# A block of a perceiver on eight cores: the filler products between the second-half pieces of refinement step 0 are left out

**Profiler page.** One profiled execution on the slowest core, in us unless ns is written; L12 is line 12 of the kernel. 1 busy time (PEld: TensorE's weight loads), 2 busy tenths in 40 slices (PEclk: granted clock), 3 DMA queues, 4 the chain that ended last, 5 costly groups with the idle time before them and its releaser, 6 DMA issues. The chain is left out here.

```text
span 281.0 us, 5575 instructions; the slowest of 8 cores (274.8 to 281.0 us)
## 1 busy us (share of the span) xinstructions
PE 237.3 (84%) x2486; PEld 123.5 (44%) x2486; DVE 70.8 (25%) x248; ACT 20.5 (7%) x41; POOL 21.7 (8%) x39
## 2 busy tenths in 40 slices
PE   6699848998954839999987765899999999999972
PEld 2699615435522312222321212235863686368830
DVE  3105671015555130200200000242024202420226
ACT  1105030000301000000000000000000000005002
POOL 7000003005200110000000000010001000120000
PEclk9998875989996598989985999599999999998985
DMA  7999999999999999999999999458878877999912
GB/s 178 306 295 331 342 332 344 349 323 355 328 327 320 327 348 300 327 340 332 339 342 339 327 310 321 175 160 241 243 231 264 244 257 180 304 353 273 343 73 75
DMA packets 20806, 80.77 MB, mean 287 GB/s; under 512 B 2712, under 2 KB 3368, under 8 KB 18736
## 3 DMA queue, kind: packets, MB, share of 16 engines
q1 hardware_dynamic: 20204, 80.16, 88.1%
q10 hardware_dynamic: 580, 0.27, 0.3%
HBM read 79.90 MB, written 0.52 MB: 286 GB/s over the span
## 5 line engine op out<-in xcount | busy, mean ns | idle before, releaser
L971 PE MATMUL ps<-mem 128*4 128x256 f32 (+1 forms) x1192 | 66.4, 366 | 11.1 <-DMA mem<-in_ffn_w_dram 11.1
L990 PE MATMUL ps<-mem 128*4 128x512 f32 (+1 forms) x512 | 63.7, 630 | 3.2 <-DVE mem L683 2.4
L971 PEld LDWEIGHTS ps<-mem 128*4 128x4 f32 x1192 | 44.1, 88 | 32.1 <-DMA mem<-in_ffn_w_dram 21.3
L990 PEld LDWEIGHTS ps<-mem 128*4 128x4 f32 (+1 forms) x512 | 17.3, 89 | 41.5 <-issue 39.9
L405 POOL TENSOR_TENSOR mem<-mem 128x4 f32<-128x4 f32 (+1 forms) x9 | 7.3, 813 | 202.1 <-DVE mem L670 153.3
L722 DVE STREAM_TRANSPOSE mem<-ps 128x128 f32<-128x128 f32 x12 | 3.8, 314 | 69.6 <-PE ps L971 69.5
L704 DVE STREAM_TRANSPOSE mem<-ps 128x256 f32<-128x256 f32 x16 | 7.2, 450 | 49.0 <-PE ps L990 48.8
L869 PE MATMUL ps<-mem 128*128 128x512 f32 x32 | 17.5, 716 | 0.8 <-DVE mem L618 0.8
L951 PE MATMUL ps<-mem 128*128 128x512 f32 x32 | 17.1, 661 | 0.0
L821 PE MATMUL ps<-mem 128*128 128x128 f32 x128 | 16.5, 298 | 0.3 <-DMA mem<-in_WqT_dram 0.3
L821 PEld LDWEIGHTS ps<-mem 128*128 128x128 f32 x128 | 16.3, 213 | 0.5 <-issue 0.5
(11 more groups left out here) (157 smaller groups left out, 147.4 us busy)
## 6 DMA issues: line engine op xcount, KB each, us to landing
mem<-in_ffn_w_dram SPq DMA_DIRECT2D x103, 512.0 KB, 17.8
mem<-in_WqT_dram SPq DMA_DIRECT2D x4, 1024.0 KB, 15.6
mem<-in_WoT_dram SPq DMA_DIRECT2D x4, 1024.0 KB, 28.8
mem<-in_agg_w_dram SPq DMA_DIRECT2D x4, 1024.0 KB, 22.4
mem<-in_gate_w_dram SPq DMA_DIRECT2D x8, 512.0 KB, 14.4
mem<-in_bc_w_dram SPq DMA_DIRECT2D x8, 512.0 KB, 19.3
mem<-in_WkT_dram SPq DMA_DIRECT2D x1, 1024.0 KB, 8.4
mem<-in_WvT_dram SPq DMA_DIRECT2D x1, 1024.0 KB, 22.8
```

The lines of the kernel that those rows point to most:

```text
L971: last = nc.tensor.matmul(out[32 * n:32 * n + NB, :], hidT[i][:, at, :], piece_of(step, h)[:, n * W4 + cols.start:n * W4 + cols.stop], sta ...
L990: last = nc.tensor.matmul(hid_bank(step, i)[32 * j:32 * j + through, :], tT[:, k, 0:through], piece_of(step, h)[:, j % 2 * H4:(j % 2 + 1) ...
```

**Starting point.**

| what | value |
|---|---|
| time, median of 3 runs (lowest to highest) | 286.13 us (282.55 to 287.78) |
| the profiled execution's own time | 283.09 us |
| its span, slowest core (core 3) | 281.0 us |
| spans of cores 0 to 7 | 278.8, 275.6, 277.8, 281.0, 277.5, 274.8, 276.3, 277.5 us |
| granted TensorE clock at 178 to 180 us, cores 0 to 7 | 1.00, 1.00, 1.00, 0.50, 1.00, 1.00, 1.00, 1.00 |
| TensorE busy on core 3, 190 to 250 us | 60.0 of 60.0 us |
| DMA share on core 3, 160 to 165 us; 190 to 200 us | 1.01; 0.81 |

**Reference program.**

```python
x_norm = layer_norm(x, in_gamma, in_beta)
thought = x_norm[:, -1, :] @ agg_w + agg_b                 # (batch, 1024)
for _ in range(K_STEPS):                                   # 4 steps, the same weights
    t = layer_norm(thought, pn_gamma, pn_beta)
    t = gelu(t @ d1_w + d1_b)                              # (batch, 4096)
    thought = thought + (t @ d2_w + d2_b)
broadcast = (thought @ bc_w + bc_b)[:, None, :]
gate = sigmoid(x @ gate_w + gate_b)
out = layer_norm(x + gate * broadcast, out_gamma, out_beta)
```

**Change tried.** The function `keep_busy` and its two calls are taken out. No other instruction, wait or load differs.

```diff
-            def keep_busy():
-
-                nc.tensor.matmul(TURN[0:32, 0:W4], ones, hid, start=True, stop=True)
 
             def rows_product(k, bank_of, turned, weights):
...
                         pe.wait_ge(st_in, 4 + step)
                         sum_features(squares)
-                    if step == 0 and h >= D2 + PER:
-                        keep_busy()
...
                     if h == split_from:
                         d2_product(h, row_bank[:, P:W4], slice(P, W4), False, False).then_inc(used, 1)
-                    if step == 0 and h < HALVES - 1:
-                        keep_busy()
                 last.then_inc(rows_half, 1)
```

**Predicted.** Loads set the pace where the change acts, so only half clock behind the last landing costs time. The median of 286.1 us plus 1.4 gives 287.5 us, 8 times in 10 between 284.2 and 291.0.

**After the run.** Run time went up by 1.3%.

Without the fillers the kernel takes 288.22 us (median of 6 runs, 286.87 to 289.44) against 286.19 us (median of 6 runs beside it): a ratio of 1.0133, 95% interval 1.0074 to 1.0191, the same by the bound of 2%. The forecast was 287.5 us, between 284.2 and 291.0. On the chip of the experiments the same pair of kernels gave 1.0037, interval 0.9987 to 1.0088.

The account below looks back on a forecast made before the run.

Parts of the forecast that it names:

- the 1.4 us added: Whole kernel: growth of the slowest core, 0.7 us in an execution like the profiled one, up to 2.9 elsewhere; 1.4 taken.
- Fillers sit in idle time, so leaving them out saves nothing: End of step 0: TensorE waits for loads, 0.59 us fillers sit in idle time; removal saves nothing, no piece lands earlier.
- The clock falls on nearly all cores: Last landing of step 0: without fillers TensorE is at or near half clock (0.50) on nearly all cores.
- 2.9 us for a core, made of 0.62 and 2.26: Behind the last landing: last 24 products 1.46 us against 0.84, first 34 of step 1 6.29 against 4.03.
- No idle time from there to the last step, so the loss goes to the end: From the first products of step 1: TensorE has no idle time to the last step, so 2.9 us stays.
- The slowest core has paid already, so it grows by 0.7 us only: Core 3, at 281.0 us, fell despite fillers; others gain 2.9 us, the slowest of them reaching about 281.7.
- Slower by over 2%, if the half clock lasted twice as long into step 1: Step 1's dense products: 0.6 + 4.5 us lost, ring waits about 1.5 us longer, 292.7 us; slower by over 2%: 0.09.

**Why the prediction was right, and which terms were too large.**

The time came out at 288.2 us where 287.5 was forecast, inside the range, and its mechanism holds. Two of its terms were too large, and the spread between executions was not in the sum. That the middle came so close is in part luck: the 1.4 us added was a choice between 0.7 and 2.9, and the slowest core is mostly set by something that the forecast did not name.

**The main cause.** Without fillers TensorE runs at half clock (1.2 GHz) when the last piece of step 0 lands, on every core, and stays there for the first products of step 1: the first 34 take 5.48 us on average instead of 4.03 at full clock. On a second chip, a core whose clock is otherwise undisturbed ends 1.02 us later (277.5 against 276.5 us, over 98 and 146 cores; interval 0.7 to 1.3). Of the 2.0 us between the two medians on the first chip, this is the part that the change is shown to cost; it is far below the bound of 2%. Putting back only the last 7 of the 15 fillers brought the clock to 1.00 on all eight cores and such cores to 276.2 us, within 0.4 us of all 15; putting back only the first 8 left it at 0.50 and such cores at 277.5 us. The Trainium skill, "TensorE: Matmul & The Clock Gate", Part 1, says that the default state is throttled and activity releases the throttle. The traces agree: with the late fillers alone the clock was 0.50 from 150 to 160 us, 0.80 on average from 160 to 170 us and 1.00 behind that on core 0.

**Fillers sit in idle time, so leaving them out saves nothing.** Right. The last piece landed at 173.7 to 176.0 us without fillers and at 173.8 to 176.0 with them; the DMA share was 1.00 in both. A product with a piece took 1.03 us at half clock and still waited 0.2 to 1.4 us for the next piece, so that the 25 us at half clock ahead of the last landing cost nothing.

**The clock falls on nearly all cores.** Right: on eight of eight, with 0.50 from 170 to 174 us on each. With all fillers it fell on one core of eight in each of two profiled executions.

**2.9 us for a core, made of 0.62 and 2.26.** This is where the sum was too large. The 0.62 us of the last 24 products was counted in full, but step 1 starts with a piece from the ring and a result of VectorE, and came 1.97 us behind the last landing against 1.94 with fillers: that term is nil. The 2.26 us was read from the one core that had fallen, which happened to be close to the worst: without fillers the 34 products took 0.65 to 2.21 us more than at full clock. Their mean over eight cores was 5.48 us against 4.24 with fillers, where one core had fallen too, so the term is 1.24 us.

**"No idle time from there to the last step, so the loss goes to the end."** Not contradicted. TensorE is busy nearly throughout steps 1 to 3; behind them it waits for `bc_w`, 1.93 us with fillers and 1.43 without in one execution of each. But this sum was 1.49 us in another execution with fillers, 1.46 with the last 7 alone and 1.43 with the first 8 alone, so that no part of the loss is shown to be made up there. From the last landing to the end of the 34 products it was 7.45 us without fillers against 6.18 with them, 1.27 more; that lies within the interval of the 1.02 us measured at the end of a core (0.7 to 1.3).

**The slowest core has paid already, so it grows by 0.7 us only.** That described one execution. In 38 of 44 later executions with all fillers or none, the slowest core was one that is held at a lower clock for far longer than the end of step 0 (below). Among the other cores alone, the slowest of an execution took 278.4 us on average with fillers and 279.1 without.

**Slower by over 2%, if the half clock lasted twice as long into step 1.** Did not happen: without fillers every core was at 0.81 or 1.00 from 182 to 210 us, in all three profiled executions.

**What the forecast left out.** In many executions one or more pairs of cores are held at a granted clock of 0.81 from before 60 us to about 216 us. On the chip of the experiments that took 35 of 108 pairs with fillers and 19 of 68 without, and the time then lies between 284 and 289 us in 25 of 38 executions, against 280.5 to 282.1 in the six in which no pair was held. In the profiled execution of the first runs the 20 us from 190 to 210 us had 274 matmul instructions on a held core and 372 on one that was not, and their spans were 286.0 and 276.2 us. So the slowest core is mostly a held one, and most of the spread of the times comes from this and not from the change. What the change costs on a held core is open: held cores took 282.1 us on average with fillers (280.6 without two executions of 296.7 and 298.15 us) and 282.1 without. In all six executions of the first runs without fillers some pairs were held (21 of 24 pairs in all); the clocks of the executions with fillers beside them are known for one only. The ratio of 1.0133 may therefore hold something of this besides the 1 us of the change, which is 0.4% and agrees with the later 1.0037. Whether the change makes the hold more frequent on that first chip stays open; on the second nothing points to it. What sets off the hold is not shown.

**What to carry to other kernels.**

Work that nobody reads can pay where TensorE waits on loads and dense products follow at once; what it buys is the clock behind the last landing, so only the fillers close ahead of that point count (here the last 7 of 15), and a half clock in time that is idle anyway costs nothing. The gain is at most what the products lose until the clock is back (here 0.65 to 2.2 us), and terms that end ahead of another wait drop out of the sum. When eight cores are timed by the slowest, compare the cores of the same clock history one by one: that gave 1.02 us within 0.3 us, where the medians of whole runs of one unchanged kernel differed by 2 us.

**What the runs showed that was not expected.**

The clock is held at 0.81 pair by pair: in the profiled execution without fillers cores 0 to 5 were at 0.81 from 190 to 210 us, and cores 6 and 7 at 1.00. In another execution without fillers only cores 0 and 1 were. Busy time by stretch there:

```profile
core 0: us, PE busy (x) PEld busy (x) DVE busy (x) ACT busy (x) POOL busy (x), PEclk, DMA share, GB/s
190.00:210.00 20.00, 20.00 (x264) 13.42 (x260) 1.93 (x8) 0.51 (x2) 0.00 (x0) 0.81 0.62 205
...
core 3: us, PE busy (x) PEld busy (x) DVE busy (x) ACT busy (x) POOL busy (x), PEclk, DMA share, GB/s
190.00:210.00 20.00, 20.00 (x372) 13.82 (x365) 4.08 (x18) 0.26 (x1) 0.00 (x0) 1.00 0.83 248
```

The Trainium skill, "TensorE: Matmul & The Clock Gate", Part 1, describes a peak-current limiter that takes a whole die of four cores to 13/16 (0.81) of the clock once a third core of the die runs dense products, and while the load lasts. The traces agree on the level, and differ on the rest: cores 4 and 5 were held while 6 and 7 of the same die were not, and in 11 of the 55 executions of the experiments no core was held though all eight ran the same dense products. From about 217 us on, in step 2, the held cores were at 1.00 again, with products as dense as before.
